# Row scores in blocks of 32 queries of four heads, and row maxima stored without a transposition on TensorE

**Profile.** The page is one execution under the profiler, slowest core; times in us unless marked ns, Lnnn a source line. Parts: engine busy times, 40 slices in busy tenths (PEclk is TensorE's granted clock), DMA queues, the critical chain, the costliest instruction groups (busy, mean ns, idle before and its releaser), DMA issues.

```text
span 335.5 us, 5064 instructions
## 1 busy us (share of the span) xinstructions
PE 321.5 (96%) x1899; PEld 153.9 (46%) x1899; DVE 223.3 (67%) x376; ACT 162.9 (49%) x283; POOL 102.0 (30%) x137
## 2 busy tenths in 40 slices
PE   7799999999999999899999999999999999999966
PEld 2445444435554445455445544444454445434422
DVE  3679975995455865776687668866886776750123
ACT  1536178777433333665546544644465446444410
POOL 4110004758444444333213311331233123222210
PEclk9999999999999999999999999999999999999998
DMA  7951100363000000011011101101110110100003
GB/s 230 400 215 33 46 17 32 97 185 126 3 0 3 0 0 2 3 48 29 25 50 49 33 20 52 47 20 33 50 48 20 33 50 1 35 33 0 35 31 125
DMA packets 16792, 18.94 MB, mean 56 GB/s; under 512 B 3936, under 2 KB 13152, under 8 KB 16768
## 3 DMA queue, kind: packets, MB, share of 16 engines
q1 hardware_dynamic: 15568, 18.09, 16.7%
q10 hardware_dynamic: 1200, 0.53, 0.6%
HBM read 13.23 MB, written 5.37 MB: 55 GB/s over the span
## 4 chain that ended last, share of the span: by engine, by line
PE 78%; DVE 8%; issue 4%; ACT 3%; DMA 2%; SPq 2%; POOL 1%; POOLq 0%; DVEq 0%; ACTq 0%
PE ps L835 16%; PE ps L866 10%; PE ps L926 10%; PE ps L915 9%; PE ps L893 9%; PE ps L775 8%; PE ps L943 7%; DVE negm L675 4%; PE ps L889 4%; PE ps L781 2%; DMA x_sb<-x 2%; SPq L237 2%; DVE xnT L705 1%; PE ps L852 1%; DMA q_parts<-hbuf 1%
## 5 line engine op out<-in xcount | busy, mean ns | idle before, releaser
L675 DVE TENSOR_REDUCE negm<-ps 128x4 f32<-128x1024 f32 (+2 forms) x96 | 99.0, 1041 | 24.0 <-PE ps L893 23.8
L835 PE MATMUL ps<-xhl,mgu 128*128 128x512 f16 (+1 forms) x352 | 78.9, 379 | 0.0
L493 ACT ACTIVATE mgu<-ps 128x512 f32<-128x512 f32 x80 | 47.5, 597 | 44.9 <-PE ps L915 43.5
L493 ACT ACTIVATE early<-ps 128x512 f32<-128x512 f32 x80 | 47.3, 597 | 41.3 <-PE ps L915 39.8
L915 PE MATMUL ps<-raw,kstack 98*128 98x512 bf16 x160 | 60.2, 381 | 1.6 <-ACT early L493 1.5
L893 PE MATMUL ps<-kstack,raw 96*128 96x256 bf16 (+3 forms) x256 | 56.2, 299 | 0.0
L866 PE MATMUL ps<-mdT,hbuf 128*128 128x512 f16 (+1 forms) x176 | 52.5, 379 | 0.0
L835 PEld LDWEIGHTS ps<-xhl,mgu 128*128 128x128 f16 (+1 forms) x352 | 34.5, 99 | 38.5 <-issue 0.6
L889 PE MATMUL ps<-maskq,identb 128*128 128x128 bf16 (+2 forms) x176 | 42.9, 244 | 1.1 <-DVE negm L675 0.7
L338 POOL TENSOR_SCALAR_AFFINE_SELECT mgu<-mgu 128x512 f32<-128x512 f32 x32 | 20.3, 635 | 67.5 <-ACT mgu L493 67.3
L338 POOL TENSOR_SCALAR_AFFINE_SELECT early<-early 128x512 f32<-128x512 f32 x32 | 20.3, 634 | 64.9 <-ACT early L493 64.7
(11 more groups left out here) (89 smaller groups left out, 301.8 us busy)
## 6 DMA issues: line engine op xcount, KB each, us to landing
raw<-q_parts SPq DMA_DIRECT2D x96, 64.0 KB, 2.3
x_sb<-x SPq DMA_DIRECT2D x4, 512.0 KB, 9.5
q_parts<-hbuf SPq DMA_DIRECT2D x8, 256.0 KB, 2.2
out<-x_sb SPq DMA_DIRECT2D x8, 256.0 KB, 2.0
early<-wqT SPq DMA_DIRECT2D x1, 1024.0 KB, 8.9
wo_sb<-woT SPq DMA_DIRECT2D x1, 1024.0 KB, 16.2
q_parts<-hbuf SPq DMA_DIRECT2D x8, 128.0 KB, 1.7
raw<-wg SPq DMA_DIRECT2D x1, 680.0 KB, 10.4
```

The costliest lines, as they stand in the source:

```text
L493: nc.scalar.activation(dst, ps[:, 4 + s % 2, :].rearrange("p (h q) -> p h q", h=GH), ACT.Exp, scale=float(HD) ** -0.5).then_inc(exp_ready, 1)
L675: nc.vector.tensor_reduce(negm[:, g % 2, heads[0]:heads[-1] + 1, t], src, axis=AX.X, op=ALU.max, negate=True).then_inc(rows_used, 1)
L835: last = nc.tensor.matmul(ps[0:rows, bank, :], w[:, c, m * P:m * P + rows], xh[:, c, t], start=c == 0 and h == 0, stop=c == DC - 1 and h == 1)
```

**Starting point.**

| | before |
|---|---|
| time, median of 2 runs | 337.48 us (335.88 to 339.07) |
| profiled execution, its own time | 337.24 us |
| its span in the trace | 335.5 us |
| TensorE matmul busy | 321.5 us (96%) |
| TensorE weight load busy | 153.9 us (46%) |
| VectorE busy | 223.3 us (67%) |
| ScalarE busy | 162.9 us (49%) |
| GpSimd busy | 102.0 us (30%) |
| granted TensorE clock, mean | 0.995 |

**Computes.**

```python
xn = layernorm(x)                                   # x: (2, 512, 512)
q = (xn @ wq.T + bq).reshape(2, 512, 32, 16)
k = (xn @ wk.T + bk).reshape(2, 512, 1, 16); v = (xn @ wv.T + bv).reshape(2, 512, 1, 16)
s = einsum('bqhd,bkd->bhqk', q, k1) / sqrt(16)      # k1, v1: the one head of k, v
w = softmax(where(causal, s, -inf))
attn = einsum('bhqk,bkd->bqhd', w, v1).reshape(2, 512, 512) @ wo.T + bo
h = silu(oct_ternary_linear(xn, w_gate)) * oct_ternary_linear(xn, w_up)     # 512 -> 1360
out = x + attn + oct_ternary_linear(h, w_down)                              # 1360 -> 512
```

**Modification.** A stationary block of the row scores held 128 queries of one head. It now holds 32 queries of each of the four heads, and block j of a group's 16 needs the keys up to its own 32 queries, rounded up to 64, where a tile of 128 queries took all keys of its tile. Inside each tile of 128 the tokens of x are reordered on the host (position 4q + j holds token 32j + q), and the result is put back; the keys and values are put into natural order as they leave PSUM, and the output features of the query projection are reordered too. A stationary block is read from the stack with a step of four elements. Row maxima, 16 columns of a group, are stored from their two parts as VectorE leaves them, in runs of four elements (8 bytes), and read back as before in two rows; the transposition, its copy and their waits are gone. The query parts are stored in six transfers for each of 8 pieces where there were two.

```diff
+QB = 32
+QJ = P // QB
+UNITS = [((0, 0, 0), (1, 0, 4 * QB), (2, 1, 0)), ((3, 0, 0),), ((4, 0, 0),), ((5, 0, 0),), ((6, 0, 0),), ((7, 0, 0),)]
+ONE_BANK = 4
...
-        q_dram = nc.dram_tensor("q_parts", [3, D, TOK], BF16, kind="Internal").ap()
-
-        m_dram = nc.dram_tensor("minus_maxima", [NG, 2 * GH * TT, P], BF16, kind="Internal").ap()
+        q_dram = nc.dram_tensor("q_parts", [3, NG, TT, HD * GH, P], BF16, kind="Internal").ap()
+
+        m_dram = nc.dram_tensor("minus_maxima", [NG, 2, TT, P, QJ], BF16, kind="Internal").ap()
...
+            def store_part(u, part, src):
+                for half in range(2):
+                    sp.dma_start(q_dram[part, 2 * u + half].rearrange("t p q -> p t q"),
+                                 src[half * HD * GH:(half + 1) * HD * GH].rearrange("p (t q) -> p t q", t=TT)).then_inc(q_out[u], 16)
+
             def store_high(u):
-                b, m = u // DC, u % DC
                 sp.wait_ge(q1_ready, u + 1)
-                sp.dma_start(q_dram[0, m * P:(m + 1) * P, b * T:(b + 1) * T], qhigh[:, u, :]).then_inc(q_out[u], 16)
+                store_part(u, 0, qhigh[:, u, :])
 
             def store_low(u):
-                b, m = u // DC, u % DC
                 sp.wait_ge(q2_ready, u + 1)
+                store_part(u, 1, qlow[:, u % QSLOTS, 0, :])
                 sp.wait_ge(q3_ready, u + 1)
-                sp.dma_start(q_dram[1:3, m * P:(m + 1) * P, b * T:(b + 1) * T].rearrange("r p t -> p r t"),
-                             qlow[:, u % QSLOTS]).then_inc(q_out[u], 16)
+                store_part(u, 2, qlow[:, u % QSLOTS, 1, :])
...
             def load_stack(g):
-                sp.wait_ge(q_out[g // 2], 32)
+                sp.wait_ge(q_out[g // 2], QOUT)
                 for r, (part, _) in enumerate(PAIRS):
-                    sp.dma_start(
-                        qstack[r * HD:(r + 1) * HD, (g % SLOTS) * GW:(g % SLOTS + 1) * GW].rearrange("d (h t) -> d h t", h=GH),
-                        q_dram[part, (g % GB) * GH * HD:(g % GB + 1) * GH * HD, (g // GB) * T:(g // GB + 1) * T]
-                        .rearrange("(h d) t -> d h t", d=HD)).then_inc(stack_ld[g % 2], 16)
+                    sp.dma_start(qstack[r * HD:(r + 1) * HD, (g % SLOTS) * GW:(g % SLOTS + 1) * GW].rearrange("d (t x) -> d t x", t=TT),
+                                 q_dram[part, g].rearrange("t (d h) q -> d t (h q)", h=GH)).then_inc(stack_ld[g % 2], 16)
 
             def load_maxima(g):
-                sp.wait_ge(mt_read, g + 1)
-                sp.dma_start(m_dram[g], mrows[:, g % 2, :]).then_inc(mrow_st[g % 2], 16)
+                sp.wait_ge(mparts_ready, g + 1)
+                sp.dma_start(m_dram[g].rearrange("r t p j -> p r t j"),
+                             mparts[:, g % 2].rearrange("p r (t j) -> p r t j", t=TT)).then_inc(mrow_st[g % 2], 16)
                 sp.wait_ge(mrow_st[g % 2], 16 * (g // 2 + 1))
                 sp.dma_start(qstack[BANDS:ROWS, (g % SLOTS) * GW:(g % SLOTS + 1) * GW],
-                             m_dram[g].rearrange("(r s) q -> r (s q)", r=2)).then_inc(mrow_ld[g % 2], 16)
+                             m_dram[g].rearrange("r t p j -> r (t p j)")).then_inc(mrow_ld[g % 2], 16)
...
-            for m in (identf, ident16, identb):
+            for m in (identf, ident16):
                 nc.gpsimd.affine_select(out=m[:], in_=m[:], compare_op=ALU.not_equal, fill=1.0, base=0,
                                         pattern=[[-1, P]], channel_multiplier=1).then_inc(consts, 1)
+            nc.gpsimd.affine_select(out=pick[:], in_=pick[:], compare_op=ALU.not_equal, fill=1.0, base=0,
+                                    pattern=[[0, GH], [-1, QB]], channel_multiplier=1).then_inc(consts, 1)
             nc.gpsimd.affine_select(out=maskq[:], in_=maskq[:], compare_op=ALU.is_ge, fill=MASKED, base=0,
-                                    pattern=[[-1, P]], channel_multiplier=1).then_inc(consts, 1)
+                                    pattern=[[QB, 2], [-1, 2 * QB]], channel_multiplier=1).then_inc(consts, 1)
...
             def q_second(u):
                 act.wait_ge(qr_ready, u + 1)
                 if u >= QSLOTS:
-                    act.wait_ge(q_out[u - QSLOTS], 32)
+                    act.wait_ge(q_out[u - QSLOTS], QOUT)
                 nc.scalar.activation(qlow[:, u % QSLOTS, 0, :], qrest[u], ACT.Copy).then_inc(q2_ready, 1)
...
-                nc.scalar.activation(kvf[:, b * T:(b + 1) * T], ps[0:KV, 6 + b, :], ACT.Identity,
+                nc.scalar.activation(kvf[:, b * T:(b + 1) * T].rearrange("p (t j q) -> p t q j", j=QJ, q=QB),
+                                     ps[0:KV, 6 + b, :].rearrange("p (t q j) -> p t q j", j=QJ, q=QB), ACT.Identity,
                                      bias=bkv_sb[:, 0:1]).then_inc(kf_ready, 1)
...
             def maxima(g, n):
-                t, heads, per = UNITS[n]
-                keys = (t + 1) * P
-                bank = 4 * (g < EARLY) + 2 * (n % 2)
-                banks = slice(bank, bank + len(heads) // per)
                 dve.wait_ge(rows_ready, NU * g + n + 1)
-                if t < 2:
-                    src = ps[:, banks, 0:per * keys].rearrange("p b (h k) -> p (b h) k", h=per)
-                else:
-                    src = ps[:, banks, 0:keys]
-                nc.vector.tensor_reduce(negm[:, g % 2, heads[0]:heads[-1] + 1, t], src, axis=AX.X, op=ALU.max,
-                                        negate=True).then_inc(rows_used, 1)
+                for a, at, col in UNITS[n]:
+                    bank, keys = 4 * (g < EARLY) + 2 * (n % 2) + at, 2 * QB * (a + 1)
+                    if a < ONE_BANK:
+                        src = ps[:, bank, col:col + 2 * keys].rearrange("p (j k) -> p j k", j=2)
+                    else:
+                        src = ps[:, bank:bank + 2, 0:keys]
+                    last = nc.vector.tensor_reduce(negm[:, g % 2, 2 * a:2 * a + 2], src, axis=AX.X, op=ALU.max, negate=True)
+                last.then_inc(rows_used, 1)
 
             def split_maxima(g):
                 dve.wait_ge(rows_used, NU * (g + 1))
                 if g >= 2:
-                    dve.wait_ge(mt_ready, g - 1)
-                flat = negm[:, g % 2].rearrange("p h t -> p (h t)")
+                    dve.wait_ge(mrow_st[g % 2], 16 * (g // 2))
+                flat = negm[:, g % 2]
                 nc.vector.tensor_copy(mparts[:, g % 2, 0, :], flat).then_inc(m1_ready, 1)
                 dve.wait_ge(m1_ready, g + 1)
                 nc.vector.tensor_tensor(mparts[:, g % 2, 1, :], flat, mparts[:, g % 2, 0, :],
                                         ALU.subtract).then_inc(mparts_ready, 1)
-
-            def copy_maxima(g):
-                dve.wait_ge(mt_ready, g + 1)
-                if g >= 2:
-                    dve.wait_ge(mrow_st[g % 2], 16 * (g // 2))
-                nc.vector.tensor_copy(mrows[:, g % 2, :], ps[0:2 * GH * TT, 4 * (g + 1 < EARLY) + 3, 0:P // 2].bitcast(BF16)).then_inc(mt_read, 1)
...
                     pe.wait_ge(rows_used, NU * g + n - 1)
-                if g >= 1 and n == 3:
-                    pe.wait_ge(mt_read, g)
-                t, heads, per = UNITS[n]
-                keys = (t + 1) * P
-                for at in range(len(heads) // per):
-                    bank = 4 * (g < EARLY) + 2 * (n % 2) + at
-                    diag = ps[:, bank, 0:per * keys].rearrange("p (h k) -> p h k", h=per)[:, :, keys - P:keys]
-                    nc.tensor.matmul(diag, identb[:], maskq[:].unsqueeze(1).to_broadcast([P, per, P]),
-                                     start=True, stop=False, skip_group_check=True)
-                    for a in range(per):
-                        at_q = (g % SLOTS) * GW + heads[at * per + a] * T + t * P
-                        last = nc.tensor.matmul(ps[:, bank, a * keys:(a + 1) * keys], qstack[0:BANDS, at_q:at_q + P],
-                                                kstack[0:BANDS, (g // GB) * T:(g // GB) * T + keys],
-                                                start=False, stop=a == per - 1, skip_group_check=True)
+                qs = (qstack[0:BANDS, (g % SLOTS) * GW:(g % SLOTS + 1) * GW]
+                      .rearrange("r (t x j) -> r t x j", t=TT, j=QJ))
+                ks = kstack[0:BANDS, (g // GB) * T:(g // GB + 1) * T]
+                for a, at, col in UNITS[n]:
+                    bank, keys = 4 * (g < EARLY) + 2 * (n % 2) + at, 2 * QB * (a + 1)
+                    for odd in range(2):
+                        if a < ONE_BANK:
+                            if not odd:
+                                ends = ps[:, bank, col:col + 2 * keys].rearrange("p (j k) -> p j k", j=2)[:, :, keys - 2 * QB:keys]
+                                nc.tensor.matmul(ends, pick[:], maskq[:], start=col == 0, stop=False, skip_group_check=True)
+                            dst = ps[:, bank, col + odd * keys:col + (odd + 1) * keys]
+                        else:
+                            first = keys - (1 if odd else 2) * QB
```

(67 more changed lines are left out.)

**Predicted.** The prediction took TensorE to set the loop's pace: 337.5 us, less 10 us for fewer columns, plus 4 us for the query stores in the hidden layer, gives 331.5 us, range 325 to 341.

**Effect.** Change in run time: +4.8%.

| | before | after |
|---|---|---|
| time, median | 338.77 us (10 runs) | 353.49 us (11 runs) |
| ratio to before, 95% interval | | 1.0481 (1.0440 to 1.0522) |
| span of the profiled execution | 335.5 us | 353.0 us |
| TensorE matmul busy | 321.5 us (96%) | 315.6 us (89%) |
| VectorE busy | 223.3 us | 233.6 us |

What follows compares the result with a forecast made beforehand.

Steps and rivals of the forecast that it cites:

- 10 us of TensorE columns: Loop: fewer streamed columns and no transposition save 0.65 us a group, 10 us over 16 groups.
- 4 us more for the query stores in the hidden layer: Hidden layer: stores become four issues in SyncE's queue, which ends ScalarE's wait; 4 us of delay reach TensorE.
- VectorE's reductions shrink a little and are not the limit: Loop: VectorE's reductions get slightly smaller and do not bound the step; no size given.
- TensorE alone setting the pace of the loop: Loop: TensorE is busy almost without gaps, row units hardly ever wait, and a step takes about 11 us.
- masks at a floor of 0.06 to 0.08 us: Loop: half the new matmuls are masks of 32 to 128 columns at this floor, giving back about 0.2 us.
- 4 of 10 us of issues: Hidden layer: 24 more low-part issues are 10 us of SyncE, of which 4 us were let reach TensorE.
- the store of the maxima in runs of 8 bytes overrunning a step: Loop: store up to 3.7 us; 1 us in each of 14 steps would give 345 us; over 2% slower had 0.18.

**Why the prediction was wrong.**

The prediction was 331.5 us: 337.5 us before, less 10 us of TensorE columns (the columns that matmuls stream), and 4 us more for the query stores in the hidden layer. The measured time is 353.49 us, 4.8% slower than before.

The main cause is a term that the sum did not have: the select on GpSimd that zeroes the probabilities above the diagonal. The new token order gives it a pattern whose inner run has 4 elements, and it takes 1.58 us instead of 0.63 us. While it runs, the two VectorE operations that split the maxima into two parts, a cast and a subtraction from SBUF to SBUF, stand still: they take 1.93 us a group instead of 0.67 us. They lie between the last row unit of a step and the reductions of the next step's first unit, so TensorE waits for those reductions, 20.9 us in all where it was 0.7 us. With the old pattern put back alone, in the changed kernel, which then zeroes other elements than the new order needs, the time was 332.01 us, 21.5 us less; with the new pattern alone, in the kernel before, it was 354.40 us; with the slow select kept and only the split moved behind those reductions, it was 330.55 us. The step of the prediction that failed is "VectorE's reductions shrink a little and are not the limit", with TensorE alone setting the pace of the loop: the reductions did shrink, from 6.24 to 5.97 us a group (the mean times of a group's reductions added up), but the sentence looked only at the operations that the new units change, and not at what else VectorE does between two of them and what stands beside it on GpSimd.

That a select delays the split follows from the starts and ends: in the kernel after, a cast that alone takes 0.17 us ended at 226.16 with the selects' 226.13, and the subtraction, begun 0.11 us after a select, ended 0.12 us before that select's end, while a reduction from PSUM under a select kept its 1.22 us. The Trainium skill, "SBUF — State Buffer", section "Who interferes with whom", states that VectorE and GpSimd share a pair of SBUF ports, and that a cast can run in a mode that takes this pair, where whichever issues first holds it for its whole instruction and the other is blocked. By the same section of the Trainium skill a VectorE operation with two SBUF inputs contends with a GpSimd instruction that reads SBUF, and a reduction on this chip never contends. This case's traces agree, with the numbers above; which port it is, and in which mode the cast ran, no run here shows.

The columns of TensorE: foreseen were 0.65 us saved a group. The row units and the transposition went from 3.43 to 2.60 us, 0.83 us, and the loop's step from 11.25 to 10.42 us where the split was moved and TensorE's wait for the reductions was down to 0.4 us. The term was right in kind and about a quarter too small: it gave 0.2 us back for masks at a floor of 0.06 to 0.08 us, but masks of 32 and 64 columns with a stationary block of their own cost 0.03 and 0.04 us. A 128-column mask at 0.05 us, in the prediction's own rows, already lay below that floor.

The query stores: foreseen were 4 us. With two transfers again for each piece the kernel took 349.63 us, 3.9 us less, and the cast of the loop's first split came 4.25 us late in the changed kernel. The mechanism was the one foreseen, four issues where one was, with ScalarE waiting behind them. But a part came by a way that was not foreseen: in the 4.7 us for which TensorE then stood idle, its granted clock fell from 1.00 to 0.50, and the 16 matmuls that begin at 81.42 took 5.48 us instead of 3.45 us. The 4 us themselves were a guess, 4 of 10 us of issues, so that the size came out is partly luck.

So without the select the sum would have held: 332.01 us measured with the old pattern, 331.5 us foreseen, and against the kernel before that run's trace lost 4.3 us ahead of the loop and gained 10.0 us from there on. The strongest way to a slower time that the prediction named, the store of the maxima in runs of 8 bytes overrunning a step, is not what came. The store did become slow, 4.6 us to landing instead of 1.3 us, but no wait of the columns for the maxima shows in the kernel after, and with the split moved, in a step 1.8 us shorter, it was 1.1 us in the whole run.

**What to carry to other kernels.**

When a change reorders data, price every operation that walks over the reordered tiles, on every engine, also those that the change touches only by an access pattern: their inner run can set their time. An engine with much idle time can still hold up another one while it runs, so for an operation that gets longer off the critical path, look at what starts beside it and what stands behind that in its engine's order. Where two engines get in each other's way, moving the short operation behind the one that others wait for can be worth as much as making the long one fast: here 330.55 us with the split moved, against 332.01 us with the old pattern put back.

**What the runs showed of the hardware.**

GpSimd's select over 128 x 512 float32 elements took 637, 725 and 1,583 ns with inner runs of 128, 32 and 4 elements, about 7.5 ns for each further run. With runs of 4 it took 1,583 ns for either order of the pattern's steps.

A VectorE cast or subtraction of 128 x 16 elements took 0.17 us by itself and up to 1.37 us under a select that had started before it; a reduction from PSUM under such a select kept its 1.22 us.

A bfloat16 matmul of 32 or 64 columns with a stationary block of its own moved the next start by 0.03 to 0.04 us, where four of 128 columns in a row, in the kernel before, took 0.08 us each. The stationary blocks of the row scores that are read with a step of four elements took 113 ns to load in the mean instead of 98 ns, and no wait of TensorE for it shows.

TensorE's granted clock fell from 1.00 to 0.50 (1.2 GHz) while the engine stood idle from 75.30 to 79.98 us, and was back at 1.00 from 86 us; with an idle time of 1.9 us at the same place, in the run with two transfers for each piece, it stayed at 1.00.
